# Nine table products instead of ten, and the pairwise products in alternated quarters, in a DLRM tower

## What was changed

Feature 9 is gathered instead of multiplied, so there are nine products and seventeen gathers per tile. The last product (feature 10) is computed in two halves of 256 columns ("side 0", "side 1"), the second in three pieces. The quarters of the pairwise products of tiles 0 to 2 stand alternately with the side pieces, transposes and layers; their packing is a job of its own. The layers run per tile, and the part of layer 1 that needs only the dense features is a job of its own ("dense"). The last tile's last gather is transposed alone. At the start the gather index is packed and loaded first, the first offset is made by VectorE, low parts are made one product ahead, and the warm-up has one more transpose and seven narrow matmuls.

```diff
-BY_PRODUCT = (0, 12, 13, 22, 23, 24, 25, 11, 10, 9)
+BY_PRODUCT = (0, 12, 13, 22, 23, 24, 25, 11, 10)
...
-    GROUP = 4
-    GROUPS = [GATHERED[i:i + GROUP] for i in range(0, len(GATHERED), GROUP)]
-    NG = len(GROUPS)
-    assert all(g[-1] - g[0] == len(g) - 1 for g in GROUPS)
-
-    HI_CUTS = (0, 2, MAXC)
-    LO_CUTS = (0, 2, 6, MAXC)
-    HIS, LOS = len(HI_CUTS) - 1, len(LO_CUTS) - 1
-    WARM_UP = 16
+    GROUPS = [[1, 2, 3, 4], [5, 6, 7, 8], [9], [14, 15, 16, 17], [18, 19, 20, 21]]
+    assert sum(GROUPS, []) == GATHERED
+    FLIPS = [GROUPS] * (TILES - 1) + [GROUPS[:-1] + [GROUPS[-1][:-1], GROUPS[-1][-1:]]]
+    FLIPS_BEFORE = [sum(len(groups) for groups in FLIPS[:t]) for t in range(TILES + 1)]
+
+    HI_CUTS = [(0, 2, CHUNKS[0])] + [(0, c) for c in CHUNKS[1:]]
+    LO_CUTS = [(0, 2, 6, CHUNKS[0])] + [(0, c) for c in CHUNKS[1:]]
+    HI_BEFORE = [sum(len(cuts) - 1 for cuts in HI_CUTS[:n]) for n in range(Q + 1)]
+    LO_BEFORE = [sum(len(cuts) - 1 for cuts in LO_CUTS[:n]) for n in range(Q + 1)]
+    LOW_AT = 6
+    WARM_UP = 17
+    NARROW_WARM_UP = 7
...
-    MLPS = ((0, 2), (2, 3), (3, 4))
+    SIDES = 2
+    PIECES = ((0, 3), (3, 6), (6, CHUNKS[-1]))
 
     ORDER = """
-        product 0, product 1, flip 0.0, product 2, product 3, flip 0.1, product 4, flip 0.2,
-        product 5, flip 0.3, product 6, flip 1.0, product 7, flip 1.1, product 8, flip 1.2,
-        product 9, flip 1.3, gram 0.0, gram 0.1, gram 0.2, gram 0.3, flip 2.0, gram 1.0, gram 1.1,
-        turn 0, gram 1.2, gram 1.3, flip 2.1, turn 1, layer1 0.0, layer1 0.1, flip 2.2, flip 2.3,
-        layer2 0, gram 2.0, gram 2.1, gram 2.2, gram 2.3, layer3 0, flip 3.0, turn 2, layer1 1.0,
-        layer1 1.1, flip 3.1, layer2 1, layer3 1, flip 3.2, flip 3.3, gram 3.0, gram 3.1, gram 3.2,
-        gram 3.3, turn 3, layer1 2.0, layer1 2.1, layer2 2, layer3 2
+        product 0, product 1, flip 0.0, product 2, flip 0.1, product 3, flip 0.2, flip 0.3, product 4,
+        flip 0.4, product 5, flip 1.0, product 6, flip 1.1, flip 1.2, product 7, flip 1.3, side 0,
+        flip 1.4, gram 0.0, side 1.0, gram 0.1, side 1.1, gram 0.2, side 1.2, gram 0.3, flip 2.0,
+        pack 0, gram 1.0, dense 0, gram 1.1, flip 2.1, turn 0, gram 1.2, layer1 0.0, gram 1.3,
+        pack 1, layer1 0.1, flip 2.2, flip 2.3, layer2 0, turn 1, layer3 0, dense 1, flip 2.4,
+        layer1 1.0, gram 2.0, layer1 1.1, gram 2.1, gram 2.2, layer2 1, gram 2.3, pack 2, layer3 1,
+        flip 3.0, dense 2, turn 2, layer1 2.0, layer1 2.1, flip 3.1, layer2 2, flip 3.2, layer3 2,
+        flip 3.3, dense 3, flip 3.4, flip 3.5, gram 3.0, gram 3.1, gram 3.2, gram 3.3, pack 3, turn 3,
+        layer1 3.0, layer1 3.1, layer2 3, layer3 3
...
+            sp.dma_start(index[:], ids_g.rearrange("p (t f) -> p t f", t=TILES)).then_inc(index_loaded, 16)
             load_table(0)
             load_table(1)
-            load_ids(1, 1, 3)
             load_table(2)
             sp.dma_start(dense[:], dense_t).then_inc(dense_loaded, 16)
-            load_ids(2, 3, Q)
+            load_ids(sp, 2, 3, 6)
...
-                for g, group in enumerate(GROUPS):
-                    for i, f in enumerate(group):
+                for g, group in enumerate(FLIPS[t]):
+                    for f in group:
+                        k = GATHERED.index(f)
                         nc.gpsimd.indirect_dma_start(
-                            rows[:, t, g * GROUP + i, :], None, tables[f],
-                            bass.IndirectOffsetOnAxis(index[:, t, f:f + 1], 0)).then_inc(gathered[t][g], 16)
+                            rows[:, t, k, :], None, tables[f],
+                            bass.IndirectOffsetOnAxis(index[:, t, k:k + 1], 0)).then_inc(gathered[t][g], 16)
...
+            dve.wait_ge(row_ready, len(SIZES))
+            dve.wait_ge(id_row_loaded[0], 16)
+            size = SIZES.index(CHUNKS[0])
+            nc.vector.tensor_scalar(offset[:, 0, :], id_row[:, 0, :], minus_row[:, size:size + 1], None,
+                                    ALU.add).then_inc(offset_ready, 1)
             for kind, a, b in JOBS:
-                if kind == "product":
-                    make_onehots(a, 0, 2)
-                    make_low_part(a, 0)
-                    make_onehots(a, 2, 4)
-                    make_low_part(a, 1)
-                    make_onehots(a, 4, 6)
-                    make_low_part(a, 2)
-                    make_onehots(a, 6, CHUNKS[a])
-                    if a == Q - 1:
+                if kind == "product" or kind == "side" and a == 0:
+                    n = Q - 1 if kind == "side" else a
+                    if n == 0:
+                        make_onehots(0, 0, 2)
+                        make_low_part(0, 0)
+                        make_onehots(0, 2, 4)
+                        make_low_part(0, 1)
+                        make_onehots(0, 4, LOW_AT)
+                        make_low_part(0, 2)
+                    else:
+                        make_onehots(n, 0, LOW_AT)
+                    if n + 1 < Q:
+                        make_low_part(n + 1, 0)
...
-                elif kind == "gram" and b == QUARTERS - 1:
+                elif kind == "pack":
...
-            act.dma_start(index[:], ids.rearrange("(t p) f -> p t f", p=P)).then_inc(index_loaded, 16)
+            load_ids(act, 0, 0, 1)
+            load_ids(act, 1, 1, 3)
...
-            make_offset(0)
+            nc.scalar.activation(spare[:], minus_row[:, 0:1], ACT.Identity,
+                                 bias=minus_row[:, 1:2]).then_inc(table_set_loaded, 1)
             make_high_part(0)
+            make_high_part(1)
...
+                elif kind == "side" and (a == 0 or b == len(PIECES) - 1):
+                    if a == 0:
+                        act.wait_ge(dense_loaded, 16)
+                        nc.scalar.activation(et[:, :, 0], dense[:], ACT.Copy).then_inc(dense_placed, 1)
+                    act.wait_ge(side_done, a + 1)
+                    w = B // SIDES
+                    nc.scalar.activation(et[:, a * w:(a + 1) * w, BY_PRODUCT[-1] + 1], product_ps(Q - 1 + a)[:, 0:w],
+                                         ACT.Copy).then_inc(product_drained, 1)
                 elif kind == "flip":
...
+            for _ in range(NARROW_WARM_UP):
+                nc.tensor.matmul(flip_ps[:, 0, 0:BLOCK], ident[:], ident[:, 0:BLOCK], start=True, stop=True)
...
+                elif kind == "side":
+                    n, w = Q - 1, B // SIDES
+                    c0, c1 = (0, CHUNKS[n]) if a == 0 else PIECES[b]
+                    if a == 0:
+                        pe.wait_ge(product_drained, n - 1)
+                        pe.wait_ge(hi_ready, HI_BEFORE[n + 1])
+                        pe.wait_ge(lo_ready, LO_BEFORE[n + 1])
+                    elif b == 0:
+                        pe.wait_ge(product_drained, n)
+                    for c in range(c0, c1):
+                        if a == 0:
+                            pe.wait_ge(onehot_ready, BEFORE[n] + c + 1)
+                        hot = onehot[:, (BEFORE[n] + c) % OBUF, a * w:(a + 1) * w]
+                        nc.tensor.matmul(product_ps(n + a)[:, 0:w], table_hi[:, n % TBUF, c, :], hot,
+                                         start=c == 0, stop=False)
+                        side = nc.tensor.matmul(product_ps(n + a)[:, 0:w], table_lo[:, n % TBUF, c, :], hot,
+                                                start=False, stop=c == CHUNKS[n] - 1)
+                    if c1 == CHUNKS[n]:
+                        side.then_inc(side_done, 1)
...
-                    n = NG * a + b
+                    n = FLIPS_BEFORE[a] + b
                     if n >= JBUF:
                         pe.wait_ge(flip_drained, n - JBUF + 1)
-                    pe.wait_ge(gathered[a][b], 16 * len(GROUPS[b]))
-                    for i in range(len(GROUPS[b])):
+                    pe.wait_ge(gathered[a][b], 16 * len(FLIPS[a][b]))
+                    for i, f in enumerate(FLIPS[a][b]):
                         flip = nc.tensor.transpose(flip_ps[:, n % JBUF, i * P:(i + 1) * P],
-                                                   rows[:, a, b * GROUP + i, :], ident[:])
+                                                   rows[:, a, GATHERED.index(f), :], ident[:])
                     flip.then_inc(flip_done, 1)
                 elif kind == "gram":
                     if b == 0:
-                        pe.wait_ge(flip_drained, NG * (a + 1))
                         if a == 0:
                             pe.wait_ge(product_drained, Q)
                             pe.wait_ge(dense_placed, 1)
                             pe.wait_ge(gram_ps_zeroed, 1)
-                        if a == 1:
+                        if a == 2:
                             pe.wait_ge(product_drained, Q + 1)
...
-                        if a >= GBUF:
-                            pe.wait_ge(pairs_t_ready, a - GBUF + 1)
+                        pe.wait_ge(flip_drained, FLIPS_BEFORE[a + 1])
...
```

(130 more changed lines are left out.)

31 lines of the change are left out of this document (17 added, 14 removed).

## The program it belongs to

```python
e = jnp.stack([tbl_0[ids[:, 0]], ..., tbl_25[ids[:, 25]]], axis=1)   # (512, 26, 128)
sd = jnp.einsum('bfd,bd->bf', e, dense)
ss = jnp.einsum('bfd,bgd->bfg', e, e)
iu, ju = jnp.triu_indices(26, k=1)
z = jnp.concatenate([dense, sd, ss[:, iu, ju]], axis=1)
h = jnp.concatenate([z, dense], axis=1)                              # (512, 607)
h = jnp.maximum(h @ W_top1 + b_top1, 0.0)                            # 512 wide
h = jnp.maximum(h @ W_top2 + b_top2, 0.0)                            # 256 wide
y = h @ W_top3
```

## The kernel as it stood

| what | value |
|---|---|
| median of three runs | 120.86 us (120.07 to 121.23) |
| the profiled execution, its own time | 121.09 us |
| its span in the profile | 119.3 us |
| TensorE busy (PE) | 99.5 us, 83% |
| GpSimd busy (POOL) | 65.2 us, 55% |
| VectorE (DVE), ScalarE (ACT) busy | 59.0 us, 56.8 us |
| mean granted TensorE clock | 0.957 |

### Its profile

How to read it: one execution, slowest core, us unless ns; L and a number is a source line. 1 busy time by engine, 2 the same in 40 slices (tenths; PEclk the granted TensorE clock), 3 DMA queues, 4 the chain that set the end, 5 groups by cost and what they waited for, 6 DMA issues and landing times.

```text
span 119.3 us, 3431 instructions
## 1 busy us (share of the span) xinstructions
PE 99.5 (83%) x1456; PEld 81.8 (69%) x1456; DVE 59.0 (49%) x162; ACT 56.8 (48%) x91; POOL 65.2 (55%) x72
## 2 busy tenths in 40 slices
PE   4829999999999999999954569999949798536993
PEld 4617788888888888887743347888745695525990
DVE  5049998999999999994042050011105021005021
ACT  0187189879669696594423151208004444403110
POOL 2077777777677777777777677776770000000000
PEclk9999999999999999999999995999976999997799
DMA  2899999586573999222212222121221000000000
GB/s 64 231 391 412 416 352 323 211 262 113 218 246 74 272 359 332 65 49 62 54 44 71 49 58 58 44 63 47 60 58 27 5 0 0 5 0 5 0 0 1
DMA packets 7681, 15.22 MB, mean 128 GB/s; under 512 B 2417, under 2 KB 4209, under 8 KB 7538
## 3 DMA queue, kind: packets, MB, share of 16 engines
q1 hardware_dynamic: 5090, 10.76, 26.1%
q0 software_dynamic: 2048, 4.20, 13.4%
q10 hardware_dynamic: 528, 0.05, 0.4%
HBM read 15.00 MB, written 0.00 MB: 126 GB/s over the span
## 4 chain that ended last, share of the span: by engine, by line
PE 78%; issue 9%; ACT 5%; DMA 4%; DVE 2%; DVEq 0%; ACTq 0%
PE gram_ps L433 11%; PE h_ps L403 10%; PE h_ps L407 10%; PE z_ps L403 9%; PE z_ps L407 9%; PE h_ps L473 6%; PE flip_ps L415 6%; PE z_ps L473 4%; DMA id_row<-ids_q 4%; PE z_ps L486 3%; PE h_ps L486 3%; PE h_ps L468 2%; PE gram_ps L447 2%; PE h_ps L498 2%; PE z_ps L468 1%
## 5 line engine op out<-in xcount | busy, mean ns | idle before, releaser
L231 POOL DMA_INDIRECT rows<-tbl,index x64 | 64.3, 1005 | 23.5 <-issue 19.2
L255 DVE TENSOR_SCALAR onehot<-offset 128x512 fp32r<-128x512 f32 x92 | 34.5, 428 | 4.4 <-ACT offset L324 4.4
L403 PE MATMUL h_ps<-onehot,table_hi 128*128 128x512 f32 x46 | 19.8, 431 | 2.7 <-DVE onehot L255 2.7
L433 PE MATMUL gram_ps<-et 128*26 128x26 f32 x1024 | 13.4, 195 | 10.3 <-issue 7.9
L348 ACT ACTIVATE et<-flip_ps 128x512 f32<-128x512 f32 x16 | 18.7, 1194 | 5.1 <-PE flip_ps L415 5.1
L433 PEld LDWEIGHTS gram_ps<-et 128*26 128x26 f32 x1024 | 11.2, 106 | 13.1 <-issue 10.7
L407 PE MATMUL h_ps<-onehot,table_lo 128*128 128x512 f32 x46 | 19.4, 421 | 0.0
L403 PE MATMUL z_ps<-onehot,table_hi 128*128 128x512 f32 x46 | 18.2, 396 | 0.0
L407 PE MATMUL z_ps<-onehot,table_lo 128*128 128x512 f32 x46 | 17.9, 390 | 0.0
L245 DVE TENSOR_TENSOR table_lo<-table,table_hi 128x512 fp32r<-128x512 f32 (+1 forms) x30 | 16.7, 555 | 0.3 <-ACT table_hi L316 0.3
L276 DVE STREAM_TRANSPOSE gram_t<-gram_ps 128x384 f32<-128x384 f32 x4 | 2.3, 583 | 25.2 <-PE gram_ps L433 25.2
(11 more groups left out here) (38 smaller groups left out, 91.9 us busy)
## 6 DMA issues: line engine op xcount, KB each, us to landing
table<-tbl SPq DMA_DIRECT2D x6, 512.0 KB, 4.3
id_row<-ids_q SPq DMA_DIRECT2D x1, 1792.0 KB, 11.6
table<-tbl SPq DMA_DIRECT2D x4, 384.0 KB, 6.2
table<-tbl SPq DMA_DIRECT2D x10, 128.0 KB, 3.4
rows<-tbl,index POOLq DMA_INDIRECT x64, 2.7
w1p<-w_pairs SPq DMA_DIRECT2D x1, 768.0 KB, 7.6
id_row<-ids_q SPq DMA_DIRECT2D x1, 512.0 KB, 6.4
w1d<-w_dense SPq DMA_DIRECT2D x1, 512.0 KB, 5.2
```

Of the source, the lines that this page charges most:

```text
L231: nc.gpsimd.indirect_dma_start(rows[:, t, g * GROUP + i, :], None, tables[f], bass.IndirectOffsetOnAxis(index[:, t, f:f + 1], 0)).then_inc ...
L255: nc.vector.tensor_scalar(onehot[:, done % OBUF, :], offset[:, n % IBUF, :], float(c), None, ALU.is_equal).then_inc(onehot_ready, 1)
L403: nc.tensor.matmul(product_ps(a)[:, :], table_hi[:, a % TBUF, c, :], hot, start=c == 0, stop=False)
L433: gram = nc.tensor.matmul(gram_ps[j * BLOCK:j * BLOCK + F, a % GBUF, i // HALF, o:o + F], e[:, 1:N], e[:, 0:F], start=True, stop=True)
```

## Expected

TensorE's order set the end before; the gathers would afterwards. Tile 3's pairwise products start near 96.3 us instead of 102.75, 6.4 us earlier; with a 16.5 us tail the span is about 113 us, the time 114.5 us (112.4 to 117.8).

## Timing with the edit

New time over old: 1.061, so slower.

The changed kernel takes 128.17 us (median of four runs, 127.11 to 128.72) where the kernel before took 120.72 us in the same comparison: a ratio of 1.061, 95% interval 1.052 to 1.070. It is slower, and the forecast was 114.5 us. Some executions of a kernel fall into a slower state, so each ratio here compares fast executions alone (of the kernel before in the experiments three of thirteen, 119.82 to 121.61 us) and can differ from the quotient of the two medians.

A forecast was written before the change was run, and what follows sets the result against it.

The forecast's parts named there:

- It is full in the product stage: Product stage before: TensorE busy 20.0 of 20 us with 96 matmuls, 0.21 us each, its order setting the end.
- Its whole sum for TensorE: TensorE alone would reach the last tile's pairwise products about 10 us earlier, near 93 us instead of 102.75.
- alternating hides about 5 us of the issue time of tiles 0 to 2: Pairwise products: alternating short matmuls with wide ones should hide about 5 us of the 7.9 us of "issue".
- tile 3 keeps its own: Last tile's pairwise products: their "issue" time would remain, outside the about 5 of 7.9 us hidden.
- the gathers become the limit: Last tile: the last gather lands at 95.0 to 96.4 us, so its pairwise products start near 96.3 us.
- no earlier index: Start of the gathers: without the index coming up to 1.4 us earlier, the last gather starts at 93.7 us.
- the mean cadence: Gathers: 64 start from 5.9 to 88.5 us, one per 1.31 us, so four more cost 5.2 us.
- an earlier first product: Kernel start: an earlier first product should give about 1 us of its 2.7 us wait.
- The tail: From tile 3's pairwise products to the span's end: 16.5 us, nearly unchanged, perhaps 0.3 us saved by the dense part.
- The removed product's 20 matmuls: Product stage: removing a product of ten chunks saves TensorE 20 matmuls, or 4.2 us.
- The halves of the split product: Last product: splitting it costs little more if a half-width matmul takes half the time.
- The rival named: TensorE's order: 8 us of new waits at rows, packs and drains, lower clock, late gathers; 122.3 us; slower 0.03.

The follow-up runs named there:

- the old feeding: Changed kernel with the kernel before's product feeding: high part in two cuts, low part in three, made within its own product between one-hots; 118.21 us, ratio 0.974.

## Looking back

### Why the prediction was wrong

The prediction was 114.5 us, 112.4 to 117.8, with 0.93 for faster; measured were 128.17 us, slower by 6%.

**The main cause.** The change makes the low part of the next table on VectorE between the sixth one-hot of the running product and the rest. That low part needs ScalarE's high part, and ScalarE makes it only after it has drained the previous product and copied transposed features. (Before that product's end it could not start in any case: the high and low parts have two buffers, and the previous product uses the one to be filled. A third buffer was not tried.) VectorE stood 15.1 us for high parts, in eight waits, with one-hots queued behind it that TensorE needed for the running product; TensorE stood 13.6 us for them, in seven. Moving the low part behind the last one-hot, and nothing else, brought the kernel from 128.2 to 119.3 us, in timings where the kernel before took 122.3 (120.7 beside the 128.2); the old cuts and order of high and low parts brought it to 118.2 there; the new ones alone, put into the kernel before, made that 139.5 us, 15% slower; and the high part made one copy earlier, all else as in the change, left 7.6 us of the 13.6 and took 121.0 us.

**The step that failed: the product stage was taken as TensorE's alone.** "It is full in the product stage" was read from a window of 20 us in which TensorE was busy for 20.0 us. The same row has VectorE at 19.68 us of 20. Two engines were full there: ten one-hots and a low part are 5.0 us of VectorE's time in the changed kernel, and a product took 5.0 us before, so VectorE had nothing to spare for a wait ahead of one-hots that the running product needs. The prediction took over a product's time as its matmuls' time, and asked of the moved low part nothing: not what it waits for, nor what stands behind it. Its whole sum for TensorE, about 10 us earlier at the last tile, rested on that; in the trace TensorE came 7.05 us later (109.80 instead of 102.75 us). Without the 13.6 us it would have come there at 96.2 us, an estimate from these two numbers, and not at the 93 us of the sum. The Trainium skill says in "Perfetto Trace Analysis", section "Optimization Strategy", that a gap repeated on the engine that should be saturated may point to too few buffers for the next tile. The trace shows such a gap, of 2.09 us before the seventh chunk in the round shown, but no buffer was added in any run; moving the low part was enough to remove TensorE's waits for one-hots. The same page, section "Tensor Engine Instruction (MATMUL, LD_WEIGHTS)", has VectorE and ScalarE as strictly in order; the trace agrees, as no one-hot passed the waiting low part in its 2.45 us.

**That alternating hides about 5 us of the issue time of tiles 0 to 2 agrees with the trace; that tile 3 keeps its own does not.** "issue" on the pairwise products of tiles 0 to 2 went from 5.9 to 1.0 us, and tile 3 lost its 1.96 us too, though nothing alternates there. From the start of tile 0's pairwise products to that of tile 3's it took 43.2 us instead of 46.35, with half a product more in it. No run undid the alternation alone, so this gain is read from the traces and not shown by an experiment. With the old feeding tiles 0 to 2 had 1.4 us and tile 3 had 2.15.

**That the gathers become the limit, the last one landing at 95.0 to 96.4 us, was wrong for the changed kernel, and right for the kernel without its fault only in when the last gather starts.** In the change the last gather starts at 98.0 us, and TensorE reaches its transpose at about 108.5, so the gathers weren't waited for at all. With the old feeding the last starts at 93.7 us, at the end of the forecast range of 92.3 to 93.7 that has no earlier index (the first gather came 0.3 us earlier and not 1.4), and its transpose runs at about 98.3 us, so it is not waited for either. TensorE does wait for rows there, 4.9 us in three waits inside the product stage, and 5.2 us in two with the low part moved. The prediction had counted by the mean cadence and the median landing and had not set each transposed group against its place in the order; one gather, started at 33.6 us, took 6.8 us to land where the median was 2.6, and TensorE stood 3.3 us for that group. Its rows had shown a landing of 6.8 us in the kernel before.

**About 1 us was to come from an earlier first product: it was 0.35 us.** The first product starts at 7.73 us instead of 8.08; the one-hots are made from 5.7 us on, but then the table's first part is what comes last (its high part starts at 7.26, when the table's DMA has landed).

**The tail was to stay at 16.5 us: it took 16.2 us,** from two differences that cancel: about 2 us less in the pairwise products, and matmuls at a lower granted clock (0.79 instead of 0.90).

**The removed product's 20 matmuls were put at 4.2 us, a little too low.** The 0.21 us are a mean over rows that also hold the transposes. The matmuls of a product stand 0.23 us apart, so the removed product was worth 4.6 us. The halves of the split product did take half the time, 0.12 us apart.

**The rival named** (new waits of TensorE in its order, 122.3 us) had the right kind of loss, waits of alternated work, but for the wrong thing: it looked for them at the transposes and the packs and not at VectorE's feeding, and gave them 8 us; 0.03 was far too little for it. With the two engines' busy shares taken from the one row it should have had a good part of the chance.

The forecast failed on a wait that it did not look for. But its gain is not shown either: with the fault taken out the kernel took 118.2 or 119.3 us, 0.974 and 0.989 of the kernel before, with intervals that reach above 1. So no run shows that nine products and the new order gain anything, let alone the 5% forecast.

### What to carry to other kernels

Before work is moved ahead on an engine, write down three things: what it waits for, what stands behind it in that engine's order, and who needs that. Here a part made one step ahead belonged behind everything that the running step still needed. In a stage where one engine is full, read the other engines in the same window too: a second one at 98%, as here, makes its order as critical as the first one's. And a mean cadence says when the last transfer ends, not whether the transfers in the middle come in time.

### What the runs showed of the hardware

- Gathers issued by GpSimd got longer beside wide two-input operations of VectorE. In the changed kernel one gather is busy for 2.15 us, from 28.35, where VectorE subtracts two operands of 1,280 elements from 28.19 for 1.49 us; the median is 0.95 us.

```profile
28.19 1.49 DVE L251 TENSOR_TENSOR table_lo<-table,table_hi 128x1280 fp32r<-128x1280 f32 x1 [2.21 <-ACT table_hi L331]
28.35 2.15 POOL L237 DMA_INDIRECT rows<-tbl,index  x1 [0.30 <-issue]
```

  Six gathers of 1.69 to 2.15 us began while such an operation ran, and each ended 0.81 to 0.83 us behind the operation's end, whenever it had begun: here 30.50 against 29.68 us. With the low parts cut to at most 512 elements the longest gather is 1.36 us, and the sixty-eight are busy for 68.7 us instead of 73.0, the last one starting 4.3 us earlier. The Trainium skill, "SBUF — State Buffer", section "SBUF: two separate sides", says that an operation of VectorE with two inputs in SBUF and a GpSimd operation that reads SBUF exclude each other for the length of one; the trace agrees where VectorE's operation was first. The other way it shows nothing of the kind: the operation at 42.36 us began 0.19 us before the end of the gather then running and took its usual 1.49 us. The longer gathers did not set the time here.
- The same layers of the last tile ran at different granted clocks in kernels that differ only ahead of them: 0.79 in the changed kernel, 0.90 with the old feeding and 1.00 with the low part moved, after idle times of TensorE that look much alike. The two halves of its layer 1 took 2.93 and 2.77 us, 2.83 and 1.95, and 1.60 and 1.50. What decides it was not tried; between the first and the last of these it is 2.6 us, more than the 1.1 us between the totals of the two best kernels.
- The gap of "issue" in tile 3's pairwise products (1.96 us before) was absent in the changed kernel and with the low part moved, and back, at 2.15 us, with the old feeding, though those instructions and their order are the same. It stays open.
